# Merging the two sets of sums on TensorE and making all divisors at once, in the first norm of a graph kernel

## What was changed

TensorE merges the two sets: for each tile of a chunk it multiplies both with the identity and accumulates them in PSUM, in the banks `psU` that the first loop used (`merged[0]` and `merged[1]` in turn). It begins when all adds are done and the turned indices have been copied out, and from the third chunk on waits until VectorE has read the buffer. GpSimd's merges are gone. VectorE makes the divisors of all 49 tiles in one go instead of 7 and then 42, and multiplies from PSUM. Only the first chunk is added to `x_sb` on VectorE; GpSimd adds the six others. The 13 transposes stand ahead of the last part of the first loop's sums.

```diff
+        merged = [u[:, :, :].rearrange("p k w -> p (k w)") for u in psU]
...
GpSimd:
-            def merge(c):
-                pool.tensor_tensor(acc[:, chunk(c), 0, 0:C], acc[:, chunk(c), 0, 0:C], acc[:, chunk(c), 1, 0:C], ALU.add) \
-                    .then_inc(fin_merged[0], 1)
             def final0():
-                merge(0)
-                merge(1)
-                for c in range(CHUNKS):
-                    if c + 2 < CHUNKS:
-                        merge(c + 2)
-                    if c % 2 == 1:
-                        pool.wait_ge(fin_w[0], c + 1)
-                        pool.tensor_tensor(x_sb[:, chunk(c), :], x_sb[:, chunk(c), :], work[:, 1], ALU.add).then_inc(fin_x[0], 1)
+                for c in range(1, CHUNKS):
+                    pool.wait_ge(fin_w[0], c + 1)
+                    pool.tensor_tensor(x_sb[:, chunk(c), :], x_sb[:, chunk(c), :], work[:, c % 2], ALU.add).then_inc(fin_x[0], 1)
...
TensorE:
-            weave(last_group(3), spreads=False, chain=False, middle=False)
             pe.wait_ge(raw_turn, 1)
             pe.wait_ge(logits_ready, NS // B)
             for m in range(SM):
                 tr = pe.transpose(turn_banks[m // 4][:, m % 4 * P:m % 4 * P + P], src_rows[:, m * P:m * P + P], ident[:, :])
             tr.then_inc(turned_ps, 1)
+            weave(last_group(3), spreads=False, chain=False, middle=False)
+
+            pe.wait_ge(added, NS)
+            pe.wait_ge(src_turned, len(turn_banks))
+            for c in range(CHUNKS):
+                if c >= 2:
+                    pe.wait_ge(fin_w[0], c - 1)
+                for i in range(CT):
+                    for e in range(2):
+                        mm = pe.matmul(merged[c % 2][:, i * C:i * C + C], ident[:, :], acc[:, c * CT + i, e, 0:C], start=(e == 0), stop=(e == 1))
+                mm.then_inc(fin_merged[0], 1)
...
VectorE:
-            def scales0(part, n):
+            def scales0():
                 v = fin_small[0]
-                den = acc[:, part, :, C:WX]
+                den = acc[:, 0:NT, :, C:WX]
...
             def scale_sums0(c):
                 dve.wait_ge(fin_merged[0], c + 1)
-                if c >= 2:
-                    dve.wait_ge((fin_even, fin_x[0])[c % 2], c // 2)
+                if c == 2:
+                    dve.wait_ge(fin_first, 1)
+                elif c > 2:
+                    dve.wait_ge(fin_x[0], c - 2)
                 dve.tensor_tensor(work[:, c % 2].rearrange("p t (h c) -> p t h c", h=HEADS),
-                                  acc[:, chunk(c), 0, 0:C].rearrange("p t (h c) -> p t h c", h=HEADS),
+                                  merged[c % 2][:, 0:CT * C].rearrange("p (t h c) -> p t h c", h=HEADS, t=CT),
...
             def final0():
-                scales0(chunk(0), 0)
+                scales0()
                 scale_sums0(0)
-                add_x0(0)
-                scales0(slice(CT, NT), 3)
+                add_first()
                 for c in range(CHUNKS):
                     if c + 1 < CHUNKS:
                         scale_sums0(c + 1)
                     statistics(0, c)
-                    if c % 2 == 1 and c + 1 < CHUNKS:
-                        add_x0(c + 1)
                     if c >= 1:
                         factors(0, c - 1)
```

More of the change, by code:

```diff
@@ L236, in graph_kernel @@
         msg_ready, sums_ps, added = sems("msg_ready sums_ps added")
-        raw_zero, raw_in, raw_turn, turned_ps, src_turned, place_made, fin_even = sems(
-            "raw_zero raw_in raw_turn turned_ps src_turned place_made fin_even")
+        raw_zero, raw_in, raw_turn, turned_ps, src_turned, place_made, fin_first = sems(
+            "raw_zero raw_in raw_turn turned_ps src_turned place_made fin_first")
         idx1_ready, local1_ready, S1_ready, sums1_ps, added1, iota_ps = sems(
@@ L1302, in _ @@
             weave(last_group(3), spreads=False, chain=False, middle=False)
-            def scales0(part, n):
+            def scales0():
                 v = fin_small[0]
-                den = acc[:, part, :, C:WX]
+                den = acc[:, 0:NT, :, C:WX]
                 dve.tensor_tensor(den[:, :, 0, :], den[:, :, 0, :], den[:, :, 1, :], ALU.add).then_inc(v, 1)
-                dve.wait_ge(v, n + 1)
+                dve.wait_ge(v, 1)
                 dve.tensor_scalar(den[:, :, 0, :], den[:, :, 0, :], 1e-30, None, ALU.max).then_inc(v, 1)
-                dve.wait_ge(v, n + 2)
+                dve.wait_ge(v, 2)
                 dve.reciprocal(den[:, :, 0, :], den[:, :, 0, :]).then_inc(v, 1)
-                dve.wait_ge(v, n + 3)
+                dve.wait_ge(v, 3)
             def scales1():
@@ L1334, in scale_sums0, with add_first @@
                 dve.wait_ge(fin_merged[0], c + 1)
-                if c >= 2:
-                    dve.wait_ge((fin_even, fin_x[0])[c % 2], c // 2)
+                if c == 2:
+                    dve.wait_ge(fin_first, 1)
+                elif c > 2:
+                    dve.wait_ge(fin_x[0], c - 2)
                 dve.tensor_tensor(work[:, c % 2].rearrange("p t (h c) -> p t h c", h=HEADS),
-                                  acc[:, chunk(c), 0, 0:C].rearrange("p t (h c) -> p t h c", h=HEADS),
+                                  merged[c % 2][:, 0:CT * C].rearrange("p (t h c) -> p t h c", h=HEADS, t=CT),
                                   acc[:, chunk(c), 0, C:WX].rearrange("p t (h o) -> p t h o", o=1).to_broadcast([P, CT, HEADS, CH]),
                                   ALU.mult).then_inc(fin_w[0], 1)
-            def add_x0(c):
-                dve.wait_ge(fin_w[0], c + 1)
-                dve.tensor_tensor(x_sb[:, chunk(c), :], x_sb[:, chunk(c), :], work[:, 0], ALU.add).then_inc(fin_even, 1)
+            def add_first():
+                dve.wait_ge(fin_w[0], 1)
+                dve.tensor_tensor(x_sb[:, chunk(0), :], x_sb[:, chunk(0), :], work[:, 0], ALU.add).then_inc(fin_first, 1)
             def mix_x1(c):
@@ L1362, in statistics @@
                 if rnd == 0:
-                    dve.wait_ge((fin_even, fin_x[0])[c % 2], c // 2 + 1)
+                    if c == 0:
+                        dve.wait_ge(fin_first, 1)
+                    else:
+                        dve.wait_ge(fin_x[0], c)
                 else:
```

## What the kernel has to compute

```python
hi = x[src] @ w1
hj = x[tgt] @ w2
e = leaky_relu(hi + hj, 0.3) * a
logits = e.reshape(-1, 8, 16).sum(axis=-1)
exp = exp(logits - segment_max(logits, tgt)[tgt])
attn = exp / segment_sum(exp, tgt)[tgt]
out = segment_sum(hi.reshape(-1, 8, 16) * attn[:, :, None], tgt).reshape(N, 128)
x = layernorm(x + out)                       # the first layer's norm
...
counts = maximum(segment_sum(edge_weight, tgt), 1e-8)
enhanced = segment_sum(x[src] * edge_weight[:, None], tgt) / counts[:, None]
x = layernorm(x + x * (1 - 0.3 * mask) + enhanced * (0.3 * mask))
```

## Baseline

| | |
|---|---|
| time, median of 3 executions | 4150.8 us (4143.93 to 4151.0) |
| the profiled execution | 4141.05 us, span 4139.2 us, mean granted clock of TensorE 0.957 |
| busy | TensorE 3363.0 us (81%), VectorE 3264.5 (79%), GpSimd 3077.1 (74%), ScalarE 2826.9 (68%) |
| last add of the first loop starts | 2218.73 us into the span |
| last rounded copy of the norm starts | 2270.23 us, 0.95 us long |
| first matmul of the second loop | 2277.95 us |
| granted clock of TensorE from 2220 to 2270 us | 0.53 |

### Profiler output for the unedited kernel

One profiled execution on the slowest core, in us unless ns is written; L12 is line 12 of the kernel. 1 busy time (PEld: TensorE's weight loads), 2 busy tenths in 40 slices (PEclk: granted clock), 3 DMA queues, 4 the chain that ended last, 5 costly groups with the idle time before them and its releaser, 6 DMA issues.

```text
span 4139.2 us, 113547 instructions
## 1 busy us (share of the span) xinstructions
PE 3363.0 (81%) x24310; PEld 3077.0 (74%) x24311; DVE 3264.5 (79%) x10277; ACT 2826.9 (68%) x5830; POOL 3077.1 (74%) x3131
## 2 busy tenths in 40 slices
PE   6877777777777777777773999999999999999983
PEld 5766666666666666666663998999889899898882
DVE  5777777777777777777778887988888888888887
ACT  4655555555555555555554998999999989898872
POOL 6777777777777777777773777777777777777775
PEclk8999999999999999999996999999999999999995
DMA  7322222222222222222221222222222222222222
GB/s 158 67 59 59 59 58 59 58 58 58 59 58 58 59 58 59 59 59 58 59 58 50 59 60 60 60 59 60 59 56 60 60 60 60 60 60 60 60 55 56
DMA packets 224589, 253.41 MB, mean 61 GB/s; under 512 B 100945, under 2 KB 173650, under 8 KB 224258
## 3 DMA queue, kind: packets, MB, share of 16 engines
q0 software_dynamic: 99264, 211.16, 21.9%
q1 hardware_dynamic: 124994, 39.31, 4.0%
HBM read 238.61 MB, written 14.02 MB: 61 GB/s over the span
## 4 chain that ended last, share of the span: by engine, by line
POOL 50%; issue 22%; PE 18%; DVE 5%; DMA 2%; ACT 1%; DVEq 1%; POOLq 1%; SPq 0%; ACTq 0%
POOL rows L539 50%; PE psU L803 10%; PE psP L784 5%; DMA rows<-x_rows,idx_g 1%; PE psP L710 1%; DMA rows<-hi_rows,idx_g 1%; DVE hj L1468 1%; ACT x_sb L981 1%; DVE S L1447 1%; PE psU L657 0%; POOLq L536 0%; DVE picks L1441 0%; PE psU L661 0%; DVE x_sb L1356 0%; DVEq L1468 0%
## 5 line engine op out<-in xcount | busy, mean ns | idle before, releaser
L539 POOL DMA_INDIRECT rows<-hi_rows,idx_g x1664 | 1615.5, 971 | 507.6 <-issue 496.6
L539 POOL DMA_INDIRECT rows<-x_rows,idx_g x1412 | 1377.9, 976 | 444.0 <-issue 412.0
L803 PE MATMUL psU<-x_parts,picks 128*128 128x256 f32 x9800 | 1265.4, 285 | 71.9 <-DVE picks L1441 57.8
L803 PEld LDWEIGHTS psU<-x_parts,picks 128*128 128x128 f32 x9800 | 1190.6, 190 | 76.7 <-issue 58.3
L657 PE MATMUL psU<-rows,ident 128*128 128x272 f32 x1664 | 492.8, 420 | 397.2 <-DMA rows<-hi_rows,idx_g 379.0
L951 ACT ACTIVATE picks<-picks,one_col 128x512 fp32r<-128x512 f32 x1200 | 773.9, 708 | 0.0
L1447 DVE TENSOR_SCALAR S<-psC,neg_local_g,weight_g 128x128 f32<-128x128 f32 x1680 | 676.5, 403 | 2.2 <-issue 1.3
L657 PEld LDWEIGHTS psU<-rows,ident 128*128 128x128 f32 x1664 | 290.5, 195 | 507.0 <-DMA rows<-hi_rows,idx_g 304.3
L1468 DVE TENSOR_TENSOR hj<-hj,psP 128x129 f32 x1664 | 471.5, 283 | 237.8 <-PE psP L784 191.9
L784 PE MATMUL psP<-rows,S 128*128 x3328 | 560.8, 304 | 114.5 <-SPq L448 46.5
L846 ACT ACTIVATE S<-neg_iota,neg_local_g 128x128 f32<-128x128 f32 x1680 | 531.4, 386 | 125.2 <-DVE neg_local_g L1085 117.0
(11 more groups left out here) (175 smaller groups left out, 3351.2 us busy)
## 6 DMA issues: line engine op xcount, KB each, us to landing
rows<-hi_rows,idx_g POOLq DMA_INDIRECT x1664
rows<-x_rows,idx_g POOLq DMA_INDIRECT x1412
starts<-starts_flat SPq DMA_DIRECT2D x832, 8.0 KB
starts<-starts_flat SPq DMA_DIRECT2D x832, 0.1 KB
ST<-edge_rows SPq DMA_DIRECT2D x50, 256.0 KB
through<-through_flat SPq DMA_DIRECT2D x208, 0.5 KB
hi_rows<-rows SPq DMA_DIRECT2D x12, 272.0 KB
x_rows<-x_sb SPq DMA_DIRECT2D x7, 448.0 KB, 3.0
```

Of the source, the lines that this page charges most:

```text
L539: pool.indirect_dma_start(rows[:, slot(G) + k, 0:width], None, table, bass.IndirectOffsetOnAxis(ap=idx_g[:, slot(G) // K if rnd == 0 else ...
L803: mm = pe.matmul(U[:, e, :], picks[:, t % OHS, e * P:e * P + P], x1_parts_r[:, t, :, :].rearrange("p h c -> p (h c)"), start=(t == 0 and e ...
```

## On the chip

The kernel needs nearly the same time, 0.27% less.

| | before | after |
|---|---|---|
| time, median of 10 executions | 4149.54 us (4143.93 to 4153.42) | 4137.79 us (4134.87 to 4138.98) |
| the profiled execution | 4141.05 us, span 4139.2 | 4137.22 us, span 4135.3 |
| VectorE's first work on the divisors starts | 2219.06 | 2222.63 |
| first normalisation on ScalarE, after that | 22.1 us | 13.1 us |
| last rounded copy ends, after that (the norm) | 52.1 us | 39.9 us |

The ratio is 0.9973 (95% interval 0.9965 to 0.9982): 11.75 us less, with bounds of about 7.5 and 14.5.

The account below looks back on a forecast made before the run. The norm was taken as a serial stretch for all of which the second loop waits. Gains of 5.9 and 2.4 us less a 0.7 us delay made 7.6 off a base near 4148: 4141 us, 8 in 10 between 4133 and 4150.

Parts of the forecast that it names:

- All three terms: In the norm: 5.9 us gained until the first normalisation, 2.4 in ScalarE's six steps, 0.7 lost by delayed last sums.
- The base: Whole kernel before the change: its time put nearer 4148 us, as profiled and timed executions differ by 10 us.
- The divisors: Start of the norm, on VectorE: the divisors of all tiles made together take about 3.4 us.
- The clock of the merges: TensorE's merges: clock at 0.50 after idling, rising within some 3 us; first chunk merged after some 5.4 us.
- The pass itself: TensorE's merges: 28 matmul passes of 128 columns a chunk take 7.2 us at 1.2 GHz, 3.6 at 2.4 GHz.
- ScalarE's steps: Norm after the first normalisation: six steps shrink from 4.4 to 4.0 us as VectorE loses three adds, 2.4 us gained.
- The transposes: End of the first loop: placed ahead of the last sums, they delay these by some 0.7 us.
- The other side: Norm: TensorE stays at 1.2 GHz, 7.2 us a chunk, stretch 60 us instead of 52, 4158 us; slower had 0.05.

## Looking back

### Why the prediction was right, and where its steps were off

The forecast was 4141 us (4133 to 4150), 7.6 us less than a base of 4148 (4140.4, rounded up); the median came out at 4137.79, 11.75 us below the 4149.54 of before. Direction and range held, but the gain was more than half as large again as the sum gave. In the profiles the stretch from the end of the first loop's last `psU` products to the end of the norm shrank by 12.9 us: 9.0 until the first normalisation, 3.2 in the six steps of ScalarE and 0.7 ahead of the norm, where the sum had 5.9, 2.4 and a loss of 0.7. All three terms were off to the same side, so no error hid another. The base was put 1.5 us low, which brought the forecast that much nearer to the measured time.

**The main cause** of the measured gain is that GpSimd no longer merges. Its merges, 2.1 to 3.0 us a chunk, ran beside VectorE and stretched VectorE's operations: in the kernel before

```profile
2219.31 1.95 DVE L1310 TENSOR_SCALAR acc<-acc 128x56 f32<-128x56 f32 x1
...
2221.84 2.36 DVE L1337 TENSOR_TENSOR rows<-acc 128x896 f32<-128x896 f32 x1
...
2224.23 2.85 DVE L1345 TENSOR_TENSOR x_sb<-x_sb,rows 128x896 f32<-128x896 f32 x1
```

(start, length, engine, line, operation), and in the same kernel without the merges 0.19, 1.09 and 1.09 us. VectorE did not wait for the merged sums themselves: before its seven products it stood idle for 0.1 us in all. Leaving the merges out, with nothing else changed, took the norm from 52.1 to 42.6 us. Moving them to TensorE alone, with the 13 transposes ahead of the last sums, took it to 44.8 and the kernel to 0.9981 of before (0.9972 to 0.9991); this is some 8 us of the 12.9. VectorE's part on top of it, all divisors at once and three chunk adds moved to GpSimd, is the other 4.9; no run separates these two. The Trainium skill, "SBUF — State Buffer", section "Who interferes with whom", says that a VectorE instruction with two inputs in SBUF contends with a GpSimd instruction that reads SBUF, and that `tensor_scalar` can in its two-port modes. The traces agree: the product, with both inputs in SBUF, took 2.36 us beside a merge and 1.09 without, while the statistics (one input) took 1.44 us beside a GpSimd add and elsewhere.

**The divisors.** The prediction gave 3.4 us for all of them; they took 3.6 (0.57, 0.37 and 2.60 us with small gaps), 0.2 more. What it did not say is why this pays: with a short first round and the merge on TensorE, VectorE waited 2.54 us for TensorE's first chunk and made the rest of the divisors on the path; the single round fills that wait. All divisors at once, with three chunk adds moved from VectorE to GpSimd, gave 4.4 us when made alone with GpSimd still merging, in the trace; the timed difference of that run was 1.3 us, ratio 0.9995 (0.9985 to 1.0005), not clear of zero.

**The clock of the merges: the step that failed.** The prediction took the clock after a pause of 58 us, 0.50 and rising within 3 us of work, and so had the first chunk merged after 5.4 us. But TensorE comes to the merges straight from the last sums: it was idle for 1.3 us and the granted clock was 1.00 (2.4 GHz) before and after. The first product started at 3.6 us, not 5.5, the second at 6.6, not 9.0, the third at 9.7, not 12.5, and the first normalisation at 13.1, not 16.2. The gain there was 9.0 us where 5.9 were forecast. The pass itself was put at 0.13 us at full clock and took 0.113, so 3.2 us a chunk instead of 3.6. By my estimate from these numbers, some 1.8 of the 3.1 us came from the clock at the start and 1.3 from the shorter passes of three chunks. The trace of the kernel before already had the better row. There TensorE ended its transposes 1.1 us into the norm, and its clock in the first 4 us of the norm was 0.87 and 0.98 (stretch, its length, busy time of PE, PEld, DVE, ACT, POOL, then PEclk, DMA share, GB/s):

```profile
2219.06:2221.06 2.00, 1.07 (x7) 0.83 (x6) 1.96 (x2) 0.90 (x2) 1.95 (x1) 0.87 0.01 4
2221.06:2223.06 2.00, 0.00 (x0) 0.00 (x0) 1.93 (x3) 1.98 (x4) 2.00 (x2) 0.98 0.00 0
```

**ScalarE's steps: right in kind, undersized.** Forecast 4.0 us each, measured 3.84, a gain of 3.2 us instead of 2.4. ScalarE's operations now follow each other almost without a gap, so in these steps nothing more is to be had from the other engines.

**The transposes: wrong sign.** Put ahead of the last sums, they were to delay these by 0.7 us. The stretch from the last `psU` products to the end of the adds got 0.7 us shorter (34.2 to 33.5). The 13 took 1.58 us and lay where TensorE in the kernel before stood idle for 1.68 us, waiting for VectorE, so they delayed little. (Behind the sums they had taken 2.57 us in the kernel before, but 1.58 in two other kernels, so their length is no matter of the place.) With them put back behind the sums the merges started 2.05 us later, held by ScalarE's copies of the indices, and the norm took 41.9 us instead of 39.9. Their place did not set the clock of the merges: 196 passes took 22.12 us there and 22.15 in the changed kernel. Whether it sets that of the last sums stays open: with late transposes these ran at half clock in three kernels and at full clock in one, with early ones at full clock in both.

**The other side** (TensorE stays at 1.2 GHz and paces the norm with 7.2 us a chunk, 4158 us; by its own base of 4148 and 8 us more it would be 4156) did not come: the clock was 1.00 through all 22 us, and one chunk of merging took 3.2 us, less than ScalarE's 3.84.

### What to carry to other kernels

When GpSimd and VectorE both work on SBUF in a serial stretch, look in the timeline for VectorE operations of a shape that has two lengths, and see whether the longer ones end with a GpSimd operation or their own short length after it. Give GpSimd's part to an engine that is idle there, above all TensorE, which can add two tiles with an identity in PSUM, and lay work that is due anyway (here all the divisors) into the wait for its first result. For the clock, take the rows at that very place, with what the engine did just before, not those after another pause.

### What the runs showed of the hardware that was not expected

- GpSimd's merge or add of 128x896 took 2.07 us alone and up to 3.01 beside VectorE's product; VectorE's factor on 128x7 grew from 0.17 to 1.89 us beside it. The ends fit a wait for the other and not a lower rate: the factor ended at 2233.05 and GpSimd's add at 2233.03, and in the kernel before the stretched product and add ended 0.99 and 0.98 us after a merge, near the 1.09 us that they take alone.
- A product with one input in PSUM and one in SBUF was not stretched by GpSimd's add: with only the merge on TensorE one started 0.35 us before GpSimd's end and took 1.06 us. In the kernel without merges the product with both inputs in SBUF, started 0.33 us before GpSimd's end, took 1.28. No longer overlap of the first kind occurs in these traces.
- A reciprocal took 0.50 us for 56 elements a partition and 2.60 for 392: about 6.2 ns for each further element, against 1.0 ns for the add of the same divisors (0.57 less 0.22 us over 336).
- The same loop code took 2115.1 to 2129.1 us (first loop) and 1807.0 to 1813.4 us (second) in six profiled executions. A gain of some 10 us in a short stretch must be read from that stretch, since two whole spans can differ by as much in loops whose code the change leaves alone.
